# A two-layer graph kernel: window sums of the second layer written by plain DMAs in order instead of added by POOL, and other early loads and clears in the first layer

## The chip, the cores and the metric

The kernel runs on one core of one Trainium2 chip. The metric is the time of one execution on the device in microseconds; the figure for a kernel is the median of several executions.

## The reference, cut to what matters

6250 nodes with 128 features and 200000 edges, sorted by their target `dst`. Two layers follow one another, each with a layer norm and a ReLU ahead of it and a residual sum behind it.

```python
edge_index = jnp.stack([src, dst])
h = jnp.maximum(_layernorm(x), 0.0)
x = x + _L0_gnn_ref(h, bases, comps, alpha, edge_index, edge_type_50)    # relational conv: gathers h[dst], sums over src
h = jnp.maximum(_layernorm(x), 0.0)
x = x + _L1_gnn_ref(h, edge_attr_3, edge_weight, src, dst, 6250, ...)    # senders src, receivers dst

# inside the second layer, for each edge e:
w   = MLP(radial_embedding(edge_weight[e]))                  # 4 x 32 factors, two hidden layers with SiLU
ss, vv = xs[src[e]], xv[src[e]]                              # one row of 128 values gathered
mid = [w0*ss, w3*(vv . Y1)/sqrt(3), w1*ss*Y1, w2*vv]         # 256 values, Y1 = unit vector of edge_attr_3 * sqrt(3)
msg = segment_sum(mid, dst)                                  # the sum that the change is about
out = (msg_s @ W_out0, msg_v @ W_out1) / sqrt(64) / 16
```

## The kernel before

The edges stand in 1568 tiles of 128. Four tiles (`TPS`) make a step, eight steps (`RING`) a pass of a hardware loop: 392 steps (`STEPS`), 49 passes (`PASSES`). Each engine runs its own program, and semaphores order the work. A flag worked out from the edges chooses between a fast and a general branch for each layer; the fast branches run here.

**Ahead of the loops.** SP loads the inputs, transposes on PE bring the edges into columns, degrees are counted by matmuls, and the table `ytab` of the first layer is made and stored. The DRAM tensor `slots` (5 classes of 50 buckets of 1024 rows, a row has 136 values) is cleared where scatters may leave rows unwritten. `clear_slots` (two DMAs, lines 326 and 329) does classes 0 to 2 on SP's queue early on and classes 3 and 4 on ACT's queue right at the start of the first layer's branch. SP then clears `acc1`, stores `ytab` (line 408), loads the edge weights of the first 8 passes (`weights`, line 422, 16 DMAs) and, inside the branch, the first two blocks of types and targets (`tiles`, lines 440 and 441).

**The first layer's loop** (`f0`). In each step PE multiplies a window of 128 rows of `ytab` (SP, line 436, loaded about three steps ahead into four buffers) with the weighted selection `wsum` (line 1553), ACT copies the sums to `msg_out` (line 811), DVE works out the slot of each edge, and POOL scatters the four tiles with four indirect DMAs (`place`, line 626). From pass 10 on, SP loads finished buckets back (line 447), ACT and PE sum them by node (lines 796, 801, 1543) and DVE adds them to `xn`; after the last scatter the last ten groups of buckets are left. SP's queue carries, in one order, the windows, the buckets and every fourth step the next tiles.

**Between the layers.** SP stores `xtab`, the gather table of the second layer (line 504), and then loads the edge weights of passes 8 to 48 with `weights` (16 DMAs, line 422: for each of four quarters of the edges and each of four pieces of 256 edges, 8 partitions x 41 pieces of 1 KB) and two short ones (line 515). DVE waits for all of them in the third step of pass 0 (`bounded`, line 1305).

**The second layer's loop** (`f1`). The edges are cut into four quarters of 98 steps (`QUARTER`). Step `q` of a pass takes four tiles in a row from quarter `q % 4`; so four steps make one sum for each quarter. In each step:

- POOL gathers four tiles of `xtab` rows with four indirect DMAs (`gather`, line 546), up to three steps ahead into four buffers, behind DVE's `mids_ok`.
- PE computes the MLP (`mlp`, lines 1604, 1606 and 1609; `mlp_out`, line 1617), two steps ahead.
- ACT does the two SiLU (lines 860 and 862) and once a pass, in step 4, the radial functions of the next pass (lines 850, 853), for which it loads another function table and then the old one again.
- DVE forms `mid` (lines 1106 to 1118) and the selection `near1` of 32 columns a tile (line 1347), and prepares the next steps (`stage1`, lines 1091 and 1092).
- PE sums the step's four tiles over a window of 32 target rows into 32 of the 128 partitions of a PSUM bank (`window_sums`, line 1632).
- After each fourth step ACT copies the bank to `sum_out` (line 877), and POOL adds its 128 rows of 256 values to the DRAM tensor `acc1` with one indirect DMA that accumulates (line 668). The adds are in one chain: each waits for the one before it. Neighbouring windows share target rows, so the adds must accumulate.

POOL's queue holds, in this order, four gathers a step and after each fourth step the add.

**The end.** `acc1` is loaded, multiplied with the output weights and added to `xn`, which is stored.

## Time and profile before

| | |
|---|---|
| median of 3 runs | 5007.77 us (5001.51 to 5012.08) |
| the profiled execution, its own time | 5022.98 us |
| its span | 5021.2 us |
| busy: PE, DVE, ACT, POOL | 73%, 59%, 37%, 65% |
| mean granted TensorE clock | 0.829 of full speed |
| first layer's scatters | 377 to 2388 us |
| last buckets of the first layer | to about 2610 us |
| table of the second layer | 2610 to 2664 us |
| second layer's gathers | 2668 to 4951 us, with a stall from 2699 to 2757 us |

All times of the profile are from one execution. PE is TensorE's matmuls, PEld its weight loads, DVE VectorE, ACT ScalarE, POOL GpSimd, SPq and ACTq the DMA issues of SyncE and ScalarE. A line like L546 is a line of the kernel. "issue" as a releaser means that the engine waited for nothing that the profile shows. PEclk is the TensorE clock that was granted, as a part of full speed.

### The profile page before, as it was taken

The page shows a single profiled execution, that of the slowest core. Times are in us where ns is not written, and L with a number is a line of the kernel's source. Part 1 is how long each engine was busy: PE and PEld are TensorE (multiplying, and loading weights), DVE is VectorE, ACT ScalarE, POOL GpSimd, SP SyncE. Part 2 cuts the span into 40 slices and gives each one's busy share as a digit, 9 for nine tenths or more (in the row PEclk, how much of TensorE's full clock was granted, in tenths as well). Part 3 has the DMA queues.
Part 4 walks back from the last instruction along what each step waited for, and adds up shares of the span by engine and source line. Part 5 has one row for each costly group of instructions (what it writes and reads, how often), then busy time and mean ns, then how long its engine had stood idle before and what let it go on. Part 6 is the DMA issues. An engine that isn't in the chain of part 4 may idle for free. (4 is left out here: it accounts for less than half of the span.)

```text
span 5021.2 us, 81823 instructions
## 1 busy us (share of the span) xinstructions
PE 3657.1 (73%) x19084; PEld 2399.8 (48%) x19212; DVE 2957.7 (59%) x10828; ACT 1867.0 (37%) x4263; POOL 3283.5 (65%) x3262
## 2 busy tenths in 40 slices
PE   6935556666666666666663888888888888888887
PEld 5813335555555555555552444444444444444445
DVE  8826667777777777777011555555555555555553
ACT  1321115555555555555982222222222222222222
POOL 2007777777777777777002777777777777777773
PEclk7565557787777877777875999999999999999999
DMA  8484335555555555555424222222222222222223
GB/s 294 171 307 132 123 118 184 183 184 183 184 183 184 187 186 189 188 188 186 144 93 70 51 52 52 52 52 52 52 52 52 52 52 52 52 52 52 52 52 103
DMA packets 318238, 608.52 MB, mean 121 GB/s; under 512 B 72810, under 2 KB 186930, under 8 KB 318194
## 3 DMA queue, kind: packets, MB, share of 16 engines
q1 hardware_dynamic: 190674, 356.60, 21.8%
q0 software_dynamic: 114400, 224.75, 15.5%
q10 hardware_dynamic: 13120, 26.70, 1.4%
q14 instruction: 32, 0.26, 0.0%
q8 instruction: 12, 0.20, 0.0%
HBM read 393.11 MB, written 214.68 MB: 121 GB/s over the span
## 5 line engine op out<-in xcount | busy, mean ns | idle before, releaser
L546 POOL DMA_INDIRECT gmem<-xtab,gidx x1568 | 1555.3, 992 | 816.3 <-issue 720.2
L626 POOL DMA_INDIRECT slots<-msg,sidx x1564 | 1534.5, 981 | 671.9 <-issue 438.9
L1632 PE MATMUL bank<-coef_mem 128*32 128x256 f32 x3136 | 883.7, 407 | 0.0
L1106 DVE TENSOR_TENSOR coef_mem<-gmem,st_edge 128x384 f32<-128x384 f32 x392 | 226.4, 578 | 905.0 <-DMA gmem<-xtab,gidx 904.9
L1543 PE MATMUL bank<-arena,gmem 128*128 128x128 f32 x4000 | 669.6, 329 | 85.6 <-ACT gmem L801 82.6
L796 ACT ACTIVATE gmem<-iota,arena 128x128 f32<-128x128 f32 x2000 | 621.5, 390 | 224.2 <-DMA arena<-slots 205.4
L1543 PEld LDWEIGHTS bank<-arena,gmem 128*128 128x128 f32 x4000 | 598.9, 234 | 105.3 <-ACT gmem L801 51.7
L1553 PE MATMUL bank<-coef_mem 128*128 128x128 f32 x3136 | 569.8, 341 | 52.2 <-ACT msg L811 30.3
L811 ACT COPY msg<-bank 128x512 f32<-128x512 f32 x392 | 227.3, 580 | 925.7 <-DMA slots<-msg,sidx 463.2
L1553 PEld LDWEIGHTS bank<-coef_mem 128*128 128x128 f32 x3136 | 520.2, 251 | 60.3 <-issue 59.3
L862 ACT ACTIVATE coef_mem<-bank,b_m 128x256 f32<-128x256 f32 x394 | 187.0, 475 | 956.5 <-PE bank L1609 956.5
L1191 DVE TENSOR_REDUCE dupd<-rk 128x4 f32<-128x200 f32 x393 | 201.0, 512 | 547.4 <-DMA slots<-msg,sidx 537.0
L1632 PEld LDWEIGHTS bank<-coef_mem 128*32 128x32 f32 x3136 | 292.3, 113 | 455.1 <-issue 253.4
L1617 PEld LDWEIGHTS bank<-w_m,coef_mem 128*128 128x128 f32 x3152 | 399.5, 199 | 177.1 <-ACT coef_mem L862 150.5
L1617 PE MATMUL bank<-w_m,coef_mem 128*128 128x128 f32 x3152 | 475.8, 296 | 1.1 <-ACT coef_mem L862 1.1
L1528 PE MATMUL bank<-coef_mem,tab_b 128*128 128x512 bf16 x394 | 189.1, 480 | 375.3 <-DVE coef_mem L1130 374.8
L860 ACT ACTIVATE coef_mem<-bank,b_m 128x256 f32<-128x256 f32 x394 | 186.9, 474 | 675.7 <-PE bank L1604 675.1
L1606 PE MATMUL bank<-b_parts,ones_b 65*128 65x512 bf16 x394 | 158.8, 403 | 360.2 <-DVE coef_mem L1118 359.2
L1609 PE MATMUL bank<-coef_mem,w_m 128*128 128x256 f32 x788 | 301.0, 466 | 72.0 <-ACT coef_mem L860 71.7
L801 ACT ACTIVATE gmem<-gmem,ones 128x768 f32<-128x768 f32 (+1 forms) x350 | 316.5, 904 | 11.3
L1527 PEld LDWEIGHTS bank<-coef_mem,tab_b 128*128 128x128 bf16 x394 | 41.4, 105 | 577.0 <-DVE coef_mem L1130 576.2
L1158 DVE SCALAR_TENSOR_TENSOR coef_mem<-arena,coef_mem,bank 128x512 f32<-128x512 bf16 x393 | 290.1, 738 | 0.3 <-PE bank L1528 0.2
(200 smaller groups left out, 5178.2 us busy)
## 6 DMA issues: line engine op xcount, KB each, us to landing
arena<-slots SPq DMA_DIRECT2D x250, 544.0 KB
arena<-tyb SPq DMA_DIRECT2D x99, 512.0 KB
arena<-dlb SPq DMA_DIRECT2D x99, 512.0 KB
coef_mem<-ytab SPq DMA_DIRECT2D x392, 64.0 KB
gmem<-xtab,gidx POOLq DMA_INDIRECT x1568, 2.5
slots<-msg,sidx POOLq DMA_INDIRECT x1564
slots<-zero SPq DMA_DIRECT2D x2, 11662.0 KB, 41.3
slots<-zero SPq DMA_DIRECT2D x1, 13328.0 KB, 37.9
```

The source lines that it names most:

```text
L546: pool.indirect_dma_start(gat[:, s % slots, i, :], None, tab, IX(ap=gidx[:, s % RING, i:i + 1], axis=0)).then_inc(got[k][s % slots], 16)
L626: pool.indirect_dma_start(slots, IX(ap=sidx[:, q % TPS, i:i + 1], axis=0), msg_out[:, q % TPS, i, :], None).then_inc(sent[q % TPS], 16)
L796: last = nc.scalar.activation(node_hot[:, g % 2, i, :], iota[:, :], ACT.Abs, bias=mbuf[:, k, j, P:P + 1])
L801: nc.scalar.activation(h, h, ACT.Relu, bias=ones[:, 0:1], scale=-1.0).then_inc(F["node_hot_ok"], 1)
L811: C(msg_out[:, q % TPS, :, 0:D], bank[q % 2][:, :].rearrange("p (i x) -> p i x", i=TPS)).then_inc(F["sum_ok"], 1)
L1106: V.tensor_tensor(vdot[:, :, :, :], gv, unit, ALU.mult).then_inc(own, 1)
L1158: V.scalar_tensor_tensor(wsum[:, s % 2, :], dlt[:, b, (s % 4) * TPS * P:(s % 4 + 1) * TPS * P], basecol[:, bass.ds(j * RING + s, 1)], bank ...
L1543: last = T.matmul(bank[4 + k % 2][:, k // 2 * P:(k // 2 + 1) * P], node_hot[:, g % 2, i, :], mbuf[:, k, j, 0:P], start=(j == 0), stop=(j = ...
L1553: last = T.matmul(bank[q % 2][:, i * D:(i + 1) * D], wsum[:, q % 2, i * P:(i + 1) * P], win[:, q % TPS, :], start=True, stop=True)
L1609: T.matmul(bank[6][:, 256:512], w_m1[:, :], hid0, start=True, stop=True).then_inc(S["h1_mm"], 1)
L1617: last = T.matmul(wb[:, i * P:(i + 1) * P], hid1[:, (i % 2) * P:(i % 2 + 1) * P], w_m2[:, i // 2, :], start=False, stop=(i == TPS - 1))
L1632: last = T.matmul(bank[q // 4][WIN * c:WIN * (c + 1), 0:2 * D], near1[:, q % 2, i, :], mid[:, q % 2, i, :], start=(i == 0), stop=(i == TPS ...
```

## The change

In the second layer a step takes one tile from each of the four quarters (a strided slice in `stage1`), so each of the four tiles is summed into its own 32 partitions, and the bank accumulates over four steps. After four steps it holds, as before, one window of 32 rows for each quarter. The windows of a quarter are written in order by plain DMAs that overwrite: SP issues four DMAs of 32 rows for each of the first 95 windows (`PLAIN`, `write_window`). A window's first row may be a row that the window before it has summed as well; a mask `shared`, worked out on POOL ahead of the loops, marks that row, DVE makes a selection `pick_row` from it, and one more matmul per window adds the shared row of the last window's `sum_out` to the bank. The last three windows of each quarter are added by POOL after its last gather, as before. The flag takes in that windows 94 and up don't meet the next quarter's first.

The edge weights are laid out to match, by 32 DMAs with pieces of 128 edges instead of 16 with pieces of 256, and three short ones instead of two. In the first layer the first tiles are loaded early, between the clears; only classes 0 and 1 of `slots` (and the lower half of each class's last bucket) are cleared ahead of the loops; the upper halves of the buckets of classes 2 to 4 are cleared on SP's queue inside the loop, 5 buckets in each of the first 30 passes; ACT clears nothing.

```diff
-FILLED = [512] + [576] * 3 + [512]
+FILLED = [512, 576, 512, 512, 512]
+EARLY_SC = 2
+WINDOWS = QUARTER
+PLAIN = WINDOWS - 3
...
-for c in range(3):
-    clear_slots(sp, c, zeroed)
+def clear_places(row, buckets, low, done):
+    n = (CAP - low) * ROW // P
+    room = slots[bass.ds(row, buckets * CAP), :].rearrange("(h r) x -> h (r x)", h=buckets)
+    sp.dma_start(room[:, low * ROW:].rearrange("h (p x) -> p h x", p=P),
+                 zero[:, 0:n].unsqueeze(1).to_broadcast([P, buckets, n])).then_inc(done, 16)
+def clear_low(c):
+    n = CAP // 2 * ROW // P
+    row = ((c + 1) * BKT - 1) * CAP
+    sp.dma_start(slots[row:row + CAP // 2, :].rearrange("r x -> (r x)").rearrange("(p x) -> p x", p=P), zero[:, 0:n]).then_inc(zeroed, 16)
+def tiles(b, e0):
+    sp.dma_start(tyt[:, b, :], tyb[bass.ds(e0, TYPES)].rearrange("(o e) -> o e", o=1).to_broadcast([P, TYPES])).then_inc(ld_tiles[b], 16)
+    sp.dma_start(dlt[:, b, :], dlb[bass.ds(e0, TYPES)].rearrange("(o e) -> o e", o=1).to_broadcast([P, TYPES])).then_inc(ld_tiles[b], 16)
+clear_places(0, BKT - 1, FILLED[0], zeroed)
+sp.wait_ge(st_rows, 32)
+tiles(0, 0)
+tiles(1, TYPES)
+for c in range(SC):
+    if 0 < c < EARLY_SC:
+        clear_places(c * BKT * CAP, BKT - 1, FILLED[c], zeroed)
+    if c < EARLY_SC:
+        clear_places(((c + 1) * BKT - 1) * CAP, 1, CAP // 2, zeroed)
+    clear_low(c)
...
-def emb_rows(c, m):
-    r = 2 * CENTERS * (m // 2 * 4 + c) + CENTERS * (m % 2)
-    return slice(r, r + CENTERS)
+def emb_part(q, i, p0, n):
+    r = 2 * CENTERS * q + CENTERS * (i // 2)
+    return emb[r:r + CENTERS, p0 * 256:n * 256].rearrange("p (j e) -> p j e", e=256)[:, :, i % 2 * P:(i % 2 + 1) * P]
...
-    for g in range(GROUPS):
-        c, m = g // 4, g % 4
-        e0, n = c * QUARTER * STEP_EDGES, min(p1, PASSES - (c == 3))
-        w = a["edge_weight"][e0 + p0 * 1024:e0 + n * 1024].rearrange("(j m e) -> m j e", m=4, e=256)
-        sp.dma_start(emb[emb_rows(c, m), p0 * 256:n * 256].rearrange("p (j e) -> p j e", e=256),
-                     w[m:m + 1].to_broadcast([CENTERS, n - p0, 256])).then_inc(done, 16)
+    for i in range(TPS):
+        e0, n = i * QUARTER * STEP_EDGES, min(p1, PASSES - (i == TPS - 1))
+        w = a["edge_weight"][e0 + p0 * RING * P:e0 + n * RING * P].rearrange("(j q e) -> q j e", q=RING, e=P)
+        for q in range(RING):
+            sp.dma_start(emb_part(q, i, p0, n), w[q:q + 1].to_broadcast([CENTERS, n - p0, P])).then_inc(done, 16)
...
-def one_pass(j, back, loads):
+def one_pass(j, back, loads, clears):
...
+        if clears and q == RING - 2:
+            clear_places((EARLY_SC * BKT + j * BPP) * CAP, BPP, CAP // 2, zeroed_late)
...
-sp.wait_ge(st_rows, 32)
-tiles(0, 0)
-tiles(1, TYPES)
+LATE = (SC - EARLY_SC) * SC_PASSES
...
-    one_pass(j, False, 2)
-with sp.Fori(SC_PASSES, PASSES - 1) as j:
-    one_pass(j, True, 2)
-one_pass(PASSES - 1, True, 1)
+    one_pass(j, False, 2, True)
+with sp.Fori(SC_PASSES, LATE) as j:
+    one_pass(j, True, 2, True)
+with sp.Fori(LATE, PASSES - 1) as j:
+    one_pass(j, True, 2, False)
+one_pass(PASSES - 1, True, 1, False)
...
-for m in range(2):
-    e0 = EDGES // 1024 * 1024 + m * 256
-    n = min(256, EDGES - e0)
-    sp.dma_start(emb[emb_rows(3, m), (PASSES - 1) * 256:(PASSES - 1) * 256 + n],
+for q in range(3):
+    e0 = EDGES // 1024 * 1024 + q * P
+    n = min(P, EDGES - e0)
+    sp.dma_start(emb_part(q, TPS - 1, PASSES - 1, PASSES)[:, 0, 0:n],
...
-    sp.wait_ge(added["f1"][0], 16 * (QUARTER + ADD_LEAD))
+    F = K["f1"]
+    def write_window(j, h):
+        sp.wait_ge(F["sum_ok"], j * 2 + (h + 1 + LEAD))
+        for c in range(TPS):
+            node = sp.value_load(base_row[0:1, bass.ds(j * 2 + (c * QUARTER + h), 1)], min_val=0, max_val=PAD_NODE)
+            if c == 0:
+                sp.wait_ge(wrote, j * (32 * TPS) + 16 * (TPS * h + LEAD))
+            sp.dma_start(acc1[bass.ds(node, WIN), :], sum_out[WIN * c:WIN * (c + 1), h, 0, :]).then_inc(wrote, 16)
+    with sp.Fori(0, PLAIN // 2) as j:
+        for h in range(2):
+            write_window(j, h)
+    for g in range(PLAIN // 2 * 2, PLAIN):
+        write_window(g // 2, g % 2)
+    sp.wait_ge(added["f1"][0], 16 * (WINDOWS - PLAIN + ADD_LEAD))
...
-G_.tensor_tensor(wgap, wbase[:, QUARTER:], wbase[:, 0:STEPS - QUARTER], ALU.subtract).then_inc(windows_ok, 1)
+link(G_.tensor_tensor(shared[:, 1:], fidx_all[:, 1:], fidx_all[:, 0:QUARTER - 1], ALU.subtract))
+link(G_.tensor_scalar(shared[:, 1:], shared[:, 1:], pcol[:, 5:6], None, ALU.is_equal))
+G_.memset(shared[:, 0:1], 0.0)
+link(G_.memset(shared[:, PLAIN:], 0.0))
+link(G_.tensor_tensor(wgap[:, STEPS - QUARTER:], wbase[:, QUARTER:STEPS:QUARTER], wbase[:, PLAIN - 1:STEPS - QUARTER:QUARTER], ALU.subtract))
+G_.tensor_tensor(wgap[:, 0:STEPS - QUARTER], wbase[:, QUARTER:], wbase[:, 0:STEPS - QUARTER], ALU.subtract).then_inc(windows_ok, 1)
...
-with pool.Fori(0, 3 * SC_PASSES - 1) as j:
-    for q in range(RING):
-        place(j, q)
-pool.wait_ge(zeroed_late, 64)
-with pool.Fori(3 * SC_PASSES - 1, PASSES - 1) as j:
-    for q in range(RING):
-        place(j, q)
+for c in range(SC):
+    if c >= EARLY_SC:
+        pool.wait_ge(zeroed_late, 16 * SC_PASSES * (c + 1 - EARLY_SC))
+    with pool.Fori(max(c * SC_PASSES - 1, 0), min((c + 1) * SC_PASSES, PASSES) - 1) as j:
+        for q in range(RING):
+            place(j, q)
...
-        if q % 4 == 3:
-            h = q // 4
-            pool.wait_ge(F["sum_ok"], j * 2 + (h + 1 + LEAD))
-            pool.wait_ge(added["f1"][0], j * 32 + 16 * (h + ADD_LEAD))
-            pool.sem_inc(F["let_go"], 1)
-            pool.indirect_dma_start(acc1, IX(ap=fidx[:, h:h + 1], axis=0), sum_out[:, h, 0, :], None,
-                                    compute_op=ALU.add).then_inc(added["f1"][0], 16)
...
+pool.wait_ge(wrote, 16 * (TPS * PLAIN + LEAD))
+for n in range(WINDOWS - PLAIN):
+    pool.wait_ge(F["sum_ok"], PLAIN + n + 1 + LEAD)
+    pool.wait_ge(added["f1"][0], 16 * (n + ADD_LEAD))
+    pool.indirect_dma_start(acc1, IX(ap=fidx[:, n:n + 1], axis=0), sum_out[:, (PLAIN + n) % 2, 0, :], None,
+                            compute_op=ALU.add).then_inc(added["f1"][0], 16)
...
-for c in (3, 4):
-    clear_slots(act, c, zeroed_late)
...
-            act.wait_ge(added["f1"][0], j * 32 + 16 * (h - 1 + ADD_LEAD))
+            if isinstance(j, int) and h:
+                act.wait_ge(added["f1"][0], 16 * (1 + ADD_LEAD))
+            else:
+                act.wait_ge(wrote, j * (32 * TPS) + 16 * (TPS * (h - 1) + LEAD))
...
+assert PLAIN == 2 * (PASSES - 1) - 1
+with act.Fori(0, PASSES - 1) as j:
+    one_pass(j)
+one_pass(PASSES - 1)
...
-c0 = (j + s // RING) * (2 * TPS) + (q % 4 * QUARTER + q // 4) * TPS
-V.tensor_copy(st_edge[:, q, :, :], edge[:, bass.ds(c0, TPS), :])
-last = V.tensor_copy(gidx[:, q, :], edge[:, bass.ds(c0, TPS), 0])
+tiles = bass.DynSlice(j * RING + s, TPS, step=STEPS)
+V.tensor_copy(st_edge[:, q, :, :], edge[:, tiles, :])
+last = V.tensor_copy(gidx[:, q, :], edge[:, tiles, 0])
...
+V.tensor_copy(fidx[:, 0:WINDOWS - PLAIN], fidx_all[:, PLAIN:])
...
-            dve.wait_ge(emb_ld2, 16 * (GROUPS + 2))
+            dve.wait_ge(emb_ld2, 16 * (TPS * RING + 3))
...
-hold(dve)
-dve.wait_ge(added["f1"][0], j * 32 + 16 * (h - 1 + ADD_LEAD))
-V.tensor_copy(fidx[:, h:h + 1], fidx_all[:, bass.ds(j * 2 + h, 1)])
+V.scalar_tensor_tensor(pick_row[:, h, :], iota[:, :], cfix[:, 106:107],
+                       shared[:, bass.ds(j * 2 + h, 1)].to_broadcast([P, P]), ALU.is_equal, ALU.mult).then_inc(pick_ok1, 1)
...
-c = q % 4
...
-    last = T.matmul(bank[q // 4][WIN * c:WIN * (c + 1), 0:2 * D], near1[:, q % 2, i, :], mid[:, q % 2, i, :],
-                    start=(i == 0), stop=(i == TPS - 1))
+    last = T.matmul(bank[q // 4][WIN * i:WIN * (i + 1), 0:2 * D], near1[:, q % 2, i, :], mid[:, q % 2, i, :],
+                    start=(q % 4 == 0), stop=False)
+if h and q % 4 == 3:
+    pe.wait_ge(pick_ok1, j * 2 + (q // 4 + 1 + LEAD))
+    pe.wait_ge(F["sum_ok"], j * 2 + (q // 4 + LEAD))
+    last = T.matmul(bank[q // 4][:, 0:2 * D], pick_row[:, q // 4, :], sum_out[:, 1 - q // 4, 0, :], start=False, stop=True)
```

## Rows read from the trace of the kernel before

**Rows 1.** Table by stretches, the second loop: us, busy us by engine, PEclk, DMA share, GB/s.
```profile
2757.00:4951.00 2194.00, 1835.65 (x8150) 933.54 (x8150) 1220.71 (x4511) 570.10 (x1069) 1688.78 (x1641) 0.94 0.21 52
```

**Rows 2.** Groups of POOL in the second loop: count, busy us, mean ns, idle before, releasers.
```profile
L546 POOL DMA_INDIRECT gmem<-xtab,gidx x1544 | 1532.1, 992 | 528.7 <-issue 433.3 <-DVE gidx L1092 82.3 <-ACT msg L877 12.5
L668 POOL DMA_INDIRECT acc<-msg,fidx x97 | 156.7, 1615 | 34.3 <-DVE gidx L1092 17.6 <-issue 16.8
```

**Rows 3.** Timeline of POOL: start us, duration us, what; in brackets idle before.
```profile
2757.53 0.95 POOL L546 DMA_INDIRECT gmem<-xtab,gidx  x1 [58.52 <-DVE gidx L1092]
...
2767.33 1.73 POOL L668 DMA_INDIRECT acc<-msg,fidx  x1 [5.08 <-DVE gidx L1092]
...
3605.59 1.61 POOL L668 DMA_INDIRECT acc<-msg,fidx  x1 [0.30 <-DVE gidx L1092]
3607.51 1.11 POOL L546 DMA_INDIRECT gmem<-xtab,gidx  x1 [0.30 <-issue]
...
4949.84 0.94 POOL L546 DMA_INDIRECT gmem<-xtab,gidx  x1 [0.30 <-issue]
4961.49 1.61 POOL L668 DMA_INDIRECT acc<-msg,fidx  x1 [10.70 <-ACT msg L877]
```

**Rows 4.** Groups of POOL, whole span: the first layer's scatters.
```profile
L626 POOL DMA_INDIRECT slots<-msg,sidx x1564 | 1534.5, 981 | 671.9 <-issue 438.9 <-ACT msg L811 205.2 <-DVE sidx L1194 27.7
```

**Rows 5.** Operations on the tensor slots: duration ns min/median/max, first and last start.
```profile
L329 ACTq DMA_DIRECT2D slots<-zero x2: 34760/35962/37165, 302.1 to 338.4; - x2
```

**Rows 6.** Timeline at the first layer's start: SP, DVE, PE, ACT, POOL.
```profile
302.05 19.53 SPq L422 DMA_DIRECT2D arena<-in_edge_weight  x16
323.80 0.35 SPq L440 DMA_DIRECT2D arena<-tyb  x1
...
327.31 1.63 SPq L441 DMA_DIRECT2D arena<-dlb  x1
330.91 4.73 SPq L436 DMA_DIRECT2D coef_mem<-ytab  x4
...
334.36 0.62 DVE L1130 TENSOR_SCALAR coef_mem<-arena,cfix 128x512 bf16<-128x512 bf16 x2 [35.48 <-DMA arena<-dlb]
...
339.61 2.07 PE L1553 MATMUL bank<-coef_mem 128*128 128x128 f32 x8 [2.04 <-DMA coef_mem<-ytab]
...
375.66 1.07 ACT L811 COPY msg<-bank 128x512 f32<-128x512 f32 x2 [74.33 <-issue]
...
377.20 1.05 POOL L626 DMA_INDIRECT slots<-msg,sidx  x1 [195.49 <-ACT msg L811]
```

**Rows 7.** Timeline between the layers: SP's issues and DVE's wait.
```profile
2664.37 70.75 SPq L422 DMA_DIRECT2D arena<-in_edge_weight  x16
2735.17 4.71 SPq L515 DMA_DIRECT2D arena<-in_edge_weight  x2
...
2753.14 0.29 DVE L1305 TENSOR_SCALAR coef_mem<-arena 128x256 f32 x1 [59.47 <-DMA arena<-in_edge_weight]
```

**Rows 8.** DMA queues from 2670 to 2735 us: packets, MB, share of 16 engines.
```profile
q1 hardware_dynamic: 3902, 3.90, 48.2%
q0 software_dynamic: 768, 1.57, 12.1%
...
arena<-in_edge_weight SPq DMA_DIRECT2D x8, 328.0 KB
```

**Rows 9.** Timeline of PE behind the stall.
```profile
2767.28 0.38 PE L1606 MATMUL bank<-b_parts,ones_b 65*128 65x512 bf16 x1
...
2775.10 0.38 PE L1606 MATMUL bank<-b_parts,ones_b 65*128 65x512 bf16 x1
...
2776.39 0.70 PE L1609 MATMUL bank<-coef_mem,w_m 128*128 128x256 f32 x2
...
2779.43 0.38 PE L1606 MATMUL bank<-b_parts,ones_b 65*128 65x512 bf16 x1
```

**Rows 10.** Groups of PE's weight loads in the second loop.
```profile
L1632 PEld LDWEIGHTS bank<-coef_mem 128*32 128x32 f32 x3112 | 289.9, 113 | 450.9 <-issue 250.3 <-DVE coef_mem L1347 50.3
```

31 lines of the change are left out of this document (13 added, 18 removed).

## The prediction

> **What bounds the kernel now.** I read three views in this order. The table by stretches comes first, because the two layers have different limits: in the loop of the second layer POOL is busy 1689 of 2194 us and PE 1836 [rows 1], so a busy share alone names PE. The groups of POOL settle it: in that loop it does 1544 gathers and 97 adds and nothing else, and what stands before nearly every one is "issue", not another engine [rows 2]. The timeline shows the form of it: 0.30 us idle, a gather of about 0.95 us, 0.30 us idle, the next; an add of 1.61 us stands in the same file, and from its start to the start of the next gather are 1.92 us [rows 3]. POOL's own instructions set the loop's pace. From the first gather behind the stall (2757.53) to the last (4949.84) are 2192.3 us. 97 adds x 1.92 = 186.2 us of that, the first add waited 4.8 us beyond its usual 0.30, and the other 2001.3 us over 1543 intervals are 1.297 us for a gather.
>
> The first layer is the same picture: 1564 scatters of about 0.98 us, whose idle time is the same 0.30 us but for one wait of 195 us before the first of them [rows 4, 6]. So what moves the first scatter moves the end of that loop. Between the layers the chain is SP's: it issues the loads of the edge weights from 2664 to 2740, and DVE stands still for 59 us until they have landed [rows 7].
>
> **The change, part by part.**
>
> *The adds leave POOL's loop.* POOL no longer adds in the loop; three adds stand behind the last gather. Removed: 97 x 1.92 = 186.2 us, and the first add's 4.8 us, in which POOL waited with gathers ready behind it: -191 us. The gathers keep their 1.297 us, since nothing they do is changed. One bound on this: gathers in the loop take 992 ns in the mean, those before the stall about 950 (0.94 to 0.95 in [rows 3]); were that all the adds' doing, 1544 x 0.04 = 62 us more would go. I take none of it: gathers far from an add are lengthened as well. The three late adds: the last of them waits for the last window's sum as the last add does now, and the two before it fall into the 10.7 us in which POOL now waits for that sum [rows 3]: 0.
>
> What is to hide the rest: SP issues four plain writes of 32 rows for each window, one window in four steps, 4 x 4 x 1.297 = 20.8 us. SP has nothing else in its queue there. A window's writes wait for those of the window before; behind them wait SP alone and, a window later, ACT's copy into the same buffer. Until landing takes some 20 us nobody stands; if that cover went, ACT would stop and PE with it.
>
> *The matmul that carries the shared row.* The before has no such product. The nearest row is the hidden layer's, 128x128 weights and 256 f32 columns, 0.70 us [rows 9]; below it is nothing, if it fits into an idle gap. Two in a pass of eight steps are 1.4 us of PE. Where PE runs free it takes 4.33 us for a step (2775.10 to 2779.43), and the one step of a pass in which ACT changes its table takes 7.82 (2767.28 to 2775.10), 3.49 more [rows 9]. So PE needs 8 x 4.33 + 3.49 + 1.4 = 39.5 us for a pass, and POOL 32 x 1.297 = 41.5. It is hidden with 2.0 us to spare: cost 0, but see the rivals. The window sums themselves are as many as before. DVE makes the picking row, a 128x128 operation, in place of a small cast, once in four steps; it is busy 56% of the loop [rows 1]: 0. The strided copy of four tiles into st_edge has the same 24 elements: 0.
>
> *The weights load in 32 DMAs instead of 16.* This is on the chain. Now 328 KB (8 rows x 41 pieces of 1 KB) take 5.3 us each: in 65 us the queue moved 3902 packets with 48.2% of 16 engines, 0.482 x 16 x 65 / 3902 = 0.128 us for 1 KB, which is eight engines always busy, 41 x 0.128 = 5.3 us [rows 8]. After it are 32 DMAs with 41 pieces of 512 B for each row. If time goes by bytes, a piece is 0.064 us and the sum stays 16 x 5.3 = 84 us: +0. If it goes by pieces: +84 us. The gathers beside them move rows of 512 B: 1.57 MB are 3072 rows in 0.121 x 16 x 65 = 126 us, 0.041 us a row, so no piece of 512 B has to cost 0.128 [rows 8]. I stay near the end that goes by bytes, with an estimated 0.010 us more for a piece: 32 x 41 x 0.010 = +13 us.
>
> *The start of the first layer.* ACT issued two pairs of clears, 34.8 and 37.2 us for the large ones, and only then copied the first sums, at 375.66, 34 us after PE had them (339.61 + 2.07) [rows 5, 6]. POOL's first scatter stands 1.54 us behind, at 377.20. The change takes the clears off ACT and loads the first tiles long before, so DVE's wait of 35 us until 334.36 goes too. What is late next is SP: the early weights (302.05, 19.5 us for 16 DMAs), then 9.3 us to the first window at 330.91, of which 5.1 are the four tile loads (323.80 to 328.94) that move away [rows 6]. After: 32 DMAs of half the bytes, by the price above 19.5 + 32 x 8 x 0.010 = 22 us; 4.2 us to the first window; its landing now takes 8.7 us (to 339.61) beside the clears, at the least nothing, and I take half, 4.4; 2.07 us of PE, 1.54 to the scatter: 302.05 + 22 + 4.2 + 4.4 + 2.07 + 1.54 = 336.3. That is -41 us. Ends: no landing time -45; the early weights by pieces -23.
>
> *Clears inside the loop.* 30 clears of 1.39 MB go into SP's queue, one a pass, behind the seventh window and ahead of the eighth and of the tiles. The large clear of a class (49 buckets) took at most 37.2 us [rows 5], so five buckets take up to 3.8. Windows are asked for about three steps (15 us) ahead, and that hides it: 0. Without that cover it would be 30 x 3.8 = 114 us. The fewer clears ahead of the loop, and POOL's four small operations for the shared-row mask, lie in the 195 us for which POOL waits there: 0.
>
> **Sum.** -191 + 13 - 41 = -219 us on the profiled execution's 5022.98: 4804. The median of the runs is 15.2 us (0.3%) below that execution, so I forecast 4804 x 5007.77 / 5022.98 = 4790 us. Under 0.2% (10 us) this kernel's runs, 5001.51 to 5012.08, can't be told from no change.
>
> **Rivals.**
> 1. *Pieces, not bytes, set the weight loads.* For it: 0.128 us for 1 KB is slow, as if something fixed were in it; against it, 0.041 us for a gathered row. +84 in place of +13, and the start gains 23 in place of 41: 4790 + 71 + 18 = 4879.
> 2. *PE becomes the bound.* For it: the mean granted clock in the loop is 0.94 [rows 1]; if the free step that I took from a stretch at full clock ran at 0.92, a pass is 34.64/0.92 + 3.49 + 1.4/0.92 = 42.7 us, 1.2 over POOL's 41.5, x 48.25 passes = +58: 4848. Against it: part of the slow stretch already lies in the 3.49.
> 3. *The clears in the loop aren't hidden.* +114: 4904. Against it: only 1.39 MB at a time.
> 4. *The loop doesn't speed up*, because gathers are held by something that "issue" hides. 4790 + 191 = 4981. Against it: 1.92 us passed at every add, and gathers came at once after it.
> 5. *Slower than before: weight loads of PE come into the open.* Each window sum now takes another group of 32 columns than the product before it. A load takes 113 ns and lies beside the product today [rows 10]. If all eight of a step stood alone, a step is 4.33 + 0.90, a pass 8 x 5.23 + 3.49 + 1.4 = 46.7, 5.2 over POOL's: +251, 5041. It decides from 219/48.25 = 4.5 us a pass, that is with 2.0 to spare from 0.10 us a load. Against it: nothing in the row speaks of such a wait.
>
> **How the numbers follow.** Forecast 67 in 100, rival 1 12, rival 2 11, rival 3 4, rival 4 3, rival 5 3. The first five are all faster: 0.96 with their edges; 0.01 within 0.2%; 0.03 slower. Around the forecast the bounds are -13 (bytes), -4 (no landing) and some -20 for shorter gathers: 4755. Upward the range takes in rival 2 and most of the way to rival 1: 4870. Left out are some 6 of rival 1, rivals 3 to 5, and a few below.
>
> **What would show it.** POOL: no adds between gathers, pitch 1.29 to 1.30, some 2000 us from restart to last gather; a longer pitch with "mids" (DVE) as releaser is rival 2 or 5, told apart by the step of PE where it runs free. SP: 32 weight loads in 84 to 100 us (170 is rival 1). First scatter at 332 to 345. In the first layer scatters at 1.28 us throughout; gaps once a pass are rival 3. The forecast fails if PE's free step is above 4.9 us or if the writes of a window land later than 20 us.

## The result, and the profile after

The changed kernel takes 4720.66 us in the median of 4 runs (4717.71 to 4727.48), the kernel before 5009.93 us beside it (4 runs, 5001.51 to 5013.77): a ratio of 0.9427 (95% interval 0.941 to 0.9443). The forecast was 4790 us, in a range from 4755 to 4870: the direction held, and the time lies 34 us below the range. The profiled execution took 4718.42 us with a span of 4716.6, so between the two profiled executions 304.6 us went. By stages (the first and last row of each, before and after):

| stage | before | after | difference | forecast |
|---|---|---|---|---|
| start to first scatter | 377.2 | 321.7 | -55.5 | -41 |
| first to last of 1564 scatters | 2010.0 | 1996.9 | -13.1 | 0 |
| last scatter to first late weight load | 277.2 | 280.7 | +3.5 | 0 |
| first late weight load to DVE's restart | 88.8 | 77.2 | -11.6 | +13 |
| first gather behind the stall to last gather | 2192.3 | 1963.8 | -228.5 | -191 |

The rest is within 1 us. All the terms that were off by more than 10 us were off in the same direction.

The second loop after, in the table by stretches (columns as in [rows 1]):

```profile
2680.00:4645.00 1965.00, 1533.92 (x8342) 798.05 (x8342) 1208.77 (x4509) 568.98 (x1068) 1494.09 (x1544) 0.96 0.23 58
```

The group of POOL's gathers in it, in answer to [rows 2]; adds have no row there any more:

```profile
L580 POOL DMA_INDIRECT gmem<-xtab,gidx x1544 | 1494.7, 968 | 519.5 <-issue 457.2 <-DVE gidx L1133 62.0 <-DVE coef_mem L1159 0.3
```

The timeline of POOL, in answer to [rows 3]:

```profile
2680.90 0.94 POOL L580 DMA_INDIRECT gmem<-xtab,gidx  x1 [49.49 <-DVE gidx L1133]
2682.15 0.94 POOL L580 DMA_INDIRECT gmem<-xtab,gidx  x1 [0.30 <-issue]
...
4644.68 0.96 POOL L580 DMA_INDIRECT gmem<-xtab,gidx  x1 [0.30 <-issue]
4645.94 1.63 POOL L710 DMA_INDIRECT acc<-msg,fidx  x1 [0.30 <-issue]
4651.77 1.57 POOL L710 DMA_INDIRECT acc<-msg,fidx  x1 [4.21 <-issue]
4657.65 1.55 POOL L710 DMA_INDIRECT acc<-msg,fidx  x1 [4.31 <-DMA acc<-msg,fidx]
```

POOL still sets the pace: 0.30 us, a gather, 0.30 us, and no longer gap than that. From 2680.90 to 4644.68 a gather takes 1963.8 / 1543 = 1.273 us. The mean of a gather is 968 ns, against 992. The three adds at the end cost what the one cost before (71.9 us from the last gather to the end, 71.4 before).

The scatters' group, in answer to [rows 4]; then the operations on slots (shortest, median and longest, first and last start), in answer to [rows 5]: the clears have gone from ACT to SP, 30 of them into the loop.

```profile
L665 POOL DMA_INDIRECT slots<-msg,sidx x1564 | 1521.3, 973 | 643.2 <-issue 444.9 <-ACT msg L845 173.3 <-DVE sidx L1235 25.0
```

```profile
L395 SPq DMA_DIRECT2D slots<-zero x34: 406/407/34345, 52.8 to 1512.3; - x34
```

The first layer's start, then the stop between the layers (timelines, in answer to [rows 6, 7]):

```profile
302.75 11.16 SPq L443 DMA_DIRECT2D arena<-in_edge_weight  x32
...
316.09 4.16 SPq L456 DMA_DIRECT2D coef_mem<-ytab  x4
...
318.08 2.07 PE L1593 MATMUL bank<-coef_mem 128*128 128x128 f32 x8 [14.65 <-DMA coef_mem<-ytab]
...
320.19 0.58 ACT L845 COPY msg<-bank 128x512 f32<-128x512 f32 x1 [18.15 <-PE bank L1593]
...
321.71 1.05 POOL L665 DMA_INDIRECT slots<-msg,sidx  x1 [166.60 <-ACT msg L845]
```

```profile
2599.31 69.32 SPq L443 DMA_DIRECT2D arena<-in_edge_weight  x32
2668.68 2.14 SPq L534 DMA_DIRECT2D arena<-in_edge_weight  x3
...
2676.51 0.29 DVE L1346 TENSOR_SCALAR coef_mem<-arena 128x256 f32 x1 [51.77 <-DMA arena<-in_edge_weight]
```

In the second, 32 transfers are through SP a little sooner than 16 were. The DMA queues from 2605 to 2668 us, in answer to [rows 8], give 0.528 x 16 x 63 / 8992 = 0.059 us for a piece of 512 B, where the forecast had 0.074:

```profile
q1 hardware_dynamic: 8992, 4.50, 52.8%
```

PE behind the stall, in answer to [rows 9]: a step without the added product from 2695.91 to 2699.47, 3.56 us where it was 4.33; one with it to 2706.94, 3.91.

```profile
2695.91 0.38 PE L1646 MATMUL bank<-b_parts,ones_b 65*128 65x512 bf16 x1
...
2699.47 0.38 PE L1646 MATMUL bank<-b_parts,ones_b 65*128 65x512 bf16 x1
...
2703.03 0.38 PE L1646 MATMUL bank<-b_parts,ones_b 65*128 65x512 bf16 x1
...
2706.94 0.38 PE L1646 MATMUL bank<-b_parts,ones_b 65*128 65x512 bf16 x1
```

### The profile page after: what moved, and what is told of

Read it like the earlier page. It is cut to its first block and busy times, and to the rows that moved or that the text cites. A ratio compares the mean times of both kernels' runs of the same rounds, so it can differ in the third digit from the quotient of the medians.

```text
span 4716.6 us, 85042 instructions
## 1 busy us (share of the span) xinstructions
PE 3318.5 (70%) x19280; PEld 2225.1 (47%) x19408; DVE 2944.6 (62%) x10829; ACT 1866.4 (40%) x4263; POOL 3082.7 (65%) x3172
## 5 line engine op out<-in xcount | busy, mean ns | idle before, releaser
L580 POOL DMA_INDIRECT gmem<-xtab,gidx x1568 | 1517.8, 968 | 808.3 <-issue 745.7
L1593 PE MATMUL bank<-coef_mem 128*128 128x128 f32 x3136 | 538.7, 327 | 73.5 <-DMA coef_mem<-ytab 62.6
L1593 PEld LDWEIGHTS bank<-coef_mem 128*128 128x128 f32 x3136 | 489.7, 238 | 81.2 <-issue 75.8
L1671 PE MATMUL bank<-coef_mem 128*32 128x256 f32 x3136 | 507.8, 403 | 0.0
L1657 PEld LDWEIGHTS bank<-w_m,coef_mem 128*128 128x128 f32 x3152 | 416.0, 202 | 160.4 <-ACT coef_mem L896 154.9
L1649 PE MATMUL bank<-coef_mem,w_m 128*128 128x256 f32 x788 | 285.7, 445 | 65.2 <-ACT coef_mem L894 64.9
L1646 PEld LDWEIGHTS bank<-b_parts,ones_b 65*128 65x128 bf16 x394 | 38.8, 98 | 564.8 <-DVE coef_mem L1159 562.2
```

The costliest lines, as they stand in the source:

```text
L580: pool.indirect_dma_start(gat[:, s % slots, i, :], None, tab, IX(ap=gidx[:, s % RING, i:i + 1], axis=0)).then_inc(got[k][s % slots], 16)
L1593: last = T.matmul(bank[q % 2][:, i * D:(i + 1) * D], wsum[:, q % 2, i * P:(i + 1) * P], win[:, q % TPS, :], start=True, stop=True)
L1649: T.matmul(bank[6][:, 256:512], w_m1[:, :], hid0, start=True, stop=True).then_inc(S["h1_mm"], 1)
L1657: last = T.matmul(wb[:, i * P:(i + 1) * P], hid1[:, (i % 2) * P:(i % 2 + 1) * P], w_m2[:, i // 2, :], start=False, stop=(i == TPS - 1))
L1671: last = T.matmul(bank[q // 4][WIN * i:WIN * (i + 1), 0:2 * D], near1[:, q % 2, i, :], mid[:, q % 2, i, :], start=(q % 4 == 0), stop=False)
```

## The experiments

What each profile showed, in us but for the means in ns. "Weights" is from the first late load's issue to DVE's restart, "loop" from the first to the last of the 1544 gathers. All are single profiled executions; names with b_ start from the kernel before, with a_ from the one after. The means are taken from the timelines' rounded durations and can stand 1 or 2 ns from a group's own. a_wait_late has its own paragraph below.

| kernel | time | first scatter | scatter, ns | weights | loop | gather, ns |
|---|---|---|---|---|---|---|
| before | 5022.98 | 377.2 | 981 | 88.8 | 2192 | 991 |
| after | 4718.42 | 321.7 | 973 | 77.2 | 1964 | 967 |
| b_no_adds | 4816.6 | 377.3 | 980 | 91.3 | 1983 | 979 |
| b_strided | 5008.2 | 377.1 | 983 | 89.6 | 2175 | 982 |
| a_contig | 4715.5 | 322.8 | 972 | 75.2 | 1968 | 970 |
| a_one_group | 4726.4 | 322.9 | 973 | 83.4 | 1967 | 968 |
| b_sp_clears | 4983.7 | 342.0 | 983 | 93.9 | 2180 | 984 |
| a_late_tiles | 4728.7 | 329.2 | 972 | 79.9 | 1966 | 968 |
| b_start | 4951.4 | 320.1 | 982 | 92.1 | 2172 | 980 |
| b_half_passes | 5005.2 | 378.8 | 981 | 90.5 | 2174 | 979 |
| b_half_pieces | 5013.3 | 377.1 | 981 | 102.4 | 2170 | 976 |
| b_order | 5001.5 | 378.1 | 982 | 86.0 | 2173 | 978 |
| a_order | 4736.3 | 323.4 | 973 | 95.2 | 1964 | 967 |
| b_pad | 5016.0 | 378.7 | 983 | 94.2 | 2175 | 979 |
| b_sems | 5019.9 | 377.2 | 983 | 95.3 | 2176 | 983 |
| b_loops | 5007.1 | 377.4 | 982 | 94.0 | 2170 | 976 |
| b_prep | 5003.1 | 377.9 | 974 | 94.3 | 2176 | 980 |
| b_main | 4773.3 | 379.0 | 974 | 78.2 | 1961 | 965 |
| b_copies | 4814.1 | 377.4 | 983 | 89.2 | 1978 | 976 |

One reading ahead of all: the ten kernels of b_ that keep the adds in the loop have loops of 2170 to 2180 us, 2174 in the mean. The 2192.3 us from which the prediction worked are that one execution's own, by some 18 us; its gathers took 991 ns in the mean, those of the ten 976 to 984.

### The adds, the copies and the column groups

**b_no_adds** takes the adds out of POOL's loop, with the waits on them; one stays behind it.

```diff
-                            pool.wait_ge(F["sum_ok"], j * 2 + (h + 1 + LEAD))
-                            pool.wait_ge(added["f1"][0], j * 32 + 16 * (h + ADD_LEAD))
-                            pool.sem_inc(F["let_go"], 1)
-                            pool.indirect_dma_start(acc1, IX(ap=fidx[:, h:h + 1], axis=0), sum_out[:, h, 0, :], None,
```

> The kernel before, with the 97 adds of the second layer's loop left out (only the last window is added, so the second layer's sums are missing). After the change a gather takes 967 ns in the mean against 991 before, and that made the loop 37 us shorter than I had summed. Theory A: the adds did it. An add of 1.92 us shifts POOL's gathers against DVE's operations, and some then end beside an operation that lengthens them; without adds the phase stays and gathers take about 967 ns, the loop from the stall to the last gather is 1964 to 1970 us. Rival B: the contiguous copies of four tiles on DVE lengthen the gathers; they are still here, so gathers stay at 991 ns and the loop takes 2001 us.

The gathers of this kernel in its loop (the groups of POOL):

```profile
L546 POOL DMA_INDIRECT gmem<-xtab,gidx x1544 | 1513.4, 980 | 533.0 <-issue 455.9 <-DVE gidx L1087 76.2 <-DVE coef_mem L1113 0.9
```

The loop is 2174 - 1983 = 191 us shorter, the term of the prediction. Another count gives the same: in the kernel before and in the ten others with adds, the loop holds 190 to 192 us beyond its gathers and the 0.305 us ahead of each, in b_no_adds none. The mean of a gather, 980 ns, is neither the theory's 967 nor the rival's 991; it is that of the old kernels with adds. But this mean hides two changes that cancel. An add and the four gathers behind it, in b_prep (a kernel with adds, described below), and then the four gathers in the same place of a window in b_no_adds:

```profile
3597.24 1.62 POOL L677 DMA_INDIRECT acc<-msg,fidx  x1 [0.30 <-DVE gidx L1101]
3599.17 0.99 POOL L550 DMA_INDIRECT gmem<-xtab,gidx  x1 [0.31 <-issue]
3600.46 1.21 POOL L550 DMA_INDIRECT gmem<-xtab,gidx  x1 [0.30 <-issue]
3601.98 0.95 POOL L550 DMA_INDIRECT gmem<-xtab,gidx  x1 [0.31 <-DVE gidx L1101]
3603.23 0.95 POOL L550 DMA_INDIRECT gmem<-xtab,gidx  x1 [0.30 <-issue]
```

```profile
3610.43 0.95 POOL L546 DMA_INDIRECT gmem<-xtab,gidx  x1 [0.30 <-DVE gidx L1087]
3611.69 0.95 POOL L546 DMA_INDIRECT gmem<-xtab,gidx  x1 [0.30 <-issue]
3612.95 0.95 POOL L546 DMA_INDIRECT gmem<-xtab,gidx  x1 [0.31 <-issue]
3614.20 1.05 POOL L546 DMA_INDIRECT gmem<-xtab,gidx  x1 [0.30 <-issue]
```

Over the loops of the ten kernels with adds, the first two gathers behind an add take 0.99 and 1.20 us in the mean, and the four together 4.09 us (in the profile before 1.02 and 1.12, and there the second gather of the other steps is long as well, 1.01 to 1.09). The four in that place take 3.91 us in b_no_adds and 3.88 in the six kernels of the new kind in the table. So the adds do lengthen the gathers behind them, by 17 to 21 us in the loop. In b_no_adds the other twelve gathers of each window take 11.77 us in place of 11.60, which takes the 17 us back: there an ordinary gather has 952 ns in the median, against 944 to 947 in every kernel with adds and every one of the new kind. Why it is longer there is open, and so is whether an add itself acts on the gathers behind it or the shift of POOL's queue that it brings.

**b_strided** and **a_contig** exchange the two forms of the copy that picks four tiles:

```diff
-                V.tensor_copy(st_edge[:, q, :, :], edge[:, bass.ds(c0, TPS), :])
+                tiles = bass.DynSlice(j * RING + s, TPS, step=STEPS)
+                V.tensor_copy(st_edge[:, q, :, :], edge[:, tiles, :])
```

> The kernel before with the strided copies of the change (a step takes tiles from four quarters, so the sums go to wrong rows), adds kept. Theory A (the adds shift the phase): gathers stay at about 990 ns, the loop at 2190 us. Rival B (the form of the copies): gathers fall to 967 ns, the loop to 2155 us.

> The changed kernel with the contiguous copies of before (sums go to wrong rows), adds still off POOL's loop. Theory A: gathers stay at 967 ns, the loop at 1964 us. Rival B: gathers go back to 991 ns, the loop to 2001 us.

982 and 970 ns, each as in the other kernels of its kind: neither the copy's form nor which rows a gather fetches makes the difference.

**a_one_group** lets the four tiles of a step sum into one group of 32 columns, as the kernel before did:

```diff
-                        last = T.matmul(bank[q // 4][WIN * i:WIN * (i + 1), 0:2 * D], near1[:, q % 2, i, :], mid[:, q % 2, i, :],
-                                        start=(q % 4 == 0), stop=False)
+                        c = q % 4
+                        last = T.matmul(bank[q // 4][WIN * c:WIN * (c + 1), 0:2 * D], near1[:, q % 2, i, :], mid[:, q % 2, i, :],
+                                        start=(i == 0), stop=False)
```

> The changed kernel with all four tiles of a step summed into one group of 32 columns, as before, so the products can't lie beside one another (sums go to wrong rows). In the changed kernel PE is busy 1542 us of the loop against 1836, and the window sums' busy time fell from 884 to 508 us. Theory E: products into different column groups run side by side, and POOL sets the pace either way: here the window sums take about 880 us again, PE's free step is 4.3 us or more, and the loop stays near 1964 us, within 10. Rival: PE was kept off the bound only by this; then the loop gets 20 to 60 us longer, with gathers waiting for DVE.

The groups of PE in the second loop, of the kernel after and then of this one:

```profile
L1671 PE MATMUL bank<-coef_mem 128*32 128x256 f32 x3104 | 501.9, 403 | 0.0
```

```profile
L1672 PE MATMUL bank<-coef_mem 128*32 128x256 f32 x3092 | 820.0, 388 | 0.0
```

A product takes about as long in both (403 and 388 ns), but in four column groups they lie over one another more: 502 us of busy time in place of 820. The free step is 3.56 us with four groups and 4.33 with one (in the timeline of this kernel from 2710.28 to 2714.61). That agrees with the Trainium skill ("TensorEngine Tiling (Array Packing)", Key Properties), by which different tiles run their products in parallel. In the time it is worth nothing here: the loop is 1967 us, since POOL sets it either way.

### The start of the first layer

**b_sp_clears** lets SP issue all five classes' clears ahead of the loop and ACT none; the tiles stay late. **a_late_tiles** moves the first tiles of the kernel after back to the loop. **b_start** is the kernel before with the first layer's part of the change alone.

```diff
-            for c in range(3):
+            for c in range(SC):
                 clear_slots(sp, c, zeroed)
...
-                for c in (3, 4):
-                    clear_slots(act, c, zeroed_late)
```

> The kernel before with all five classes cleared early on SP's queue and none on ACT's; tiles still loaded late. Theory: the clears on ACT kept its first copy to 375.66 us and slowed SP's early weights (19.5 us for 16 DMAs) and the landing of the first window. Without them the first scatter comes at about 332 us, set by SP (weights about 11 us, tile loads about 5 us, then the window), where the changed kernel has 321.7; the execution gets 45 us shorter. Rival: the late tile loads set the start, and it stays after 340 us. A second question: a scatter took 981 ns in the mean before and 973 after. If that came from the clears' queue on ACT, it is 973 here too; if from something else in the change, it stays at 981.

> The changed kernel with the first tiles loaded where they were before, behind the early weights. Theory: what the early loading itself is worth is the four loads' place in SP's queue and their landing ahead of the first window: the first scatter comes 7 to 12 us later than 321.7, and the execution gets longer by that. Rival: nothing, as DVE has time; then it stays within 2 us.

> The kernel before with the first layer's part of the change alone: clears split and moved into the loop on SP, none on ACT, early tiles, POOL's loop in five; the second layer as before. Start: first scatter about 332 us (the early weights in 16 pieces and not 32, else as after at 322), against 377 before. Theory (something in this part makes the 10 ns): scatters 972 to 973 ns and gathers 967 to 969. Rival (it comes with the second layer's part): scatters 980 to 983, gathers 976 to 984. Time about 4965, by the theory 4940.

The timeline of b_start, SP's queue and POOL:

```profile
301.64 5.58 SPq L440 DMA_DIRECT2D arena<-in_edge_weight  x16
309.46 4.14 SPq L454 DMA_DIRECT2D coef_mem<-ytab  x4
320.13 1.05 POOL L643 DMA_INDIRECT slots<-msg,sidx  x1 [165.43 <-ACT msg L824]
```

16 early loads take 5.58 us here and 32 take 11.16 in the kernel after: 0.35 us each in both, whatever their bytes. The 19.53 us before were held up by ACT's clears: with them gone, b_sp_clears has 5.58 too, and with them kept, the 32 loads of b_main (the complement of b_start, below) take 31.48. Taking the clears off ACT is worth 35.2 us alone (342.0); the tiles are worth 7.5 (329.2 to 321.7). The doubled number of early loads costs nothing to speak of: with 16 of them the first scatter starts 1.6 us sooner. The other 12.8 lie between b_sp_clears, with every clear ahead of the loop, and a_late_tiles. In b_sp_clears SP's early loads start only at 314.29 us, 10.4 later than in a_late_tiles; that its first scatter came 10 us behind the expected 332 fits this, and the rest was not followed. b_start came in 12 us ahead of its expected 332. In b_start and in the kernel after the scatters of the loop go on at their pitch while the 30 clears are issued.

### The late weight loads

**b_half_passes** cuts each late load in two by passes (twice the transfers, pieces of 1 KB), **b_half_pieces** in two by edges (twice the transfers, pieces of 512 B), both in the old order of rows.

```diff
+                    for a0, a1 in ((0, k), (k, n - p0)):
+                        sp.dma_start(emb[emb_rows(c, m), (p0 + a0) * 256:(p0 + a1) * 256].rearrange("p (j e) -> p j e", e=256),
+                                     w[m:m + 1, a0:a1].to_broadcast([CENTERS, a1 - a0, 256])).then_inc(done, 16)
```

```diff
+                    for x in range(2):
+                        sp.dma_start(emb[emb_rows(c, m), p0 * 256:n * 256].rearrange("p (j e) -> p j e", e=256)[:, :, x * P:(x + 1) * P],
+                                     w[m:m + 1, :, x * P:(x + 1) * P].to_broadcast([CENTERS, n - p0, P])).then_inc(done, 16)
```

> The kernel before with each of the 16 late weight loads split in two by passes: 32 DMAs, pieces of 1 KB as before. The time from the first issue to DVE's restart was 88.8 us before and 77.2 after the change. Theory C: time goes by bytes, and what got shorter is the landing of the last DMAs behind the last issue (13.4 us before, 5.7 after), because half-size DMAs leave less in flight: here about 77 us as well. Rival D: the piece of 512 B is cheaper than half a piece of 1 KB; then it stays at 86 to 89 us here.

> The kernel before with each late weight load split in two by pieces: 32 DMAs with pieces of 512 B, in the layout of before. Theory C and rival D both expect about 77 us from the first issue to DVE's restart; 88 or more would put the gain on the new layout's order of rows instead.

90.5 and 102.4 us. More transfers change nothing. Smaller pieces cost 13.6 us over the 88.8 of the profile before, and 7 us over the slowest of the old kernels with whole loads (88.8 to 95.3), near the +13 of the prediction. So something else in the new layout more than pays it back. **b_order** gives the old layout the new order of rows (0, 16, ... 112, then 8, 24, ... 120), and **a_order** takes that order from the new layout: two halves of the same rows, then the rows beside them.

```diff
-                for g in range(GROUPS):
-                    c, m = g // 4, g % 4
+                for m, c in [(m, c) for x in range(2) for b in range(2) for m in [x + 2 * b] for c in range(4)]:
```

```diff
-                for i in range(TPS):
+                for q in range(RING):
+                    for i in range(TPS):
```

> The kernel before, its 16 weight transfers issued in another order, so that one after another goes to rows 0, 16, 32 ... 112 and then 8, 24 ... 120, as the new layout's do; sizes and pieces as before. Theory (the order of rows is what made the late loads quicker): from the first late issue to the restart of the loop about 77 us, as after, against 88.8 before. Rival (the size of the pieces or the number of transfers): 88 to 94. Everything else as before: gathers 976 to 991 ns, scatters 980 to 983 ns, time 5000 or 5012.

> The kernel after with its 32 weight transfers issued in another order: the two halves of the same rows one after another, then the next rows 8 on, as the pieces of the kernel before would be. Theory (the order of rows is what made the late loads quicker): from the first late issue to the restart about 95 to 102 us, against 77.2, time 4740. Rival (the order does not matter): 75 to 83 us, time 4720.

SP's queue and DVE's restart in a_order, beside those of the kernel after above:

```profile
2599.05 86.28 SPq L443 DMA_DIRECT2D arena<-in_edge_weight  x32
2685.37 2.99 SPq L534 DMA_DIRECT2D arena<-in_edge_weight  x3
2694.28 0.29 DVE L1346 TENSOR_SCALAR coef_mem<-arena 128x256 f32 x1 [65.42 <-DMA arena<-in_edge_weight]
```

The same 32 transfers, in another order only, take 95.2 us in place of 77.2 (75.2 to 83.4 in the five kernels with that order). Their queue from 2605 to 2668 us, and that of b_half_pieces from 2670 to 2735:

```profile
q1 hardware_dynamic: 6542, 3.27, 53.4%
```

```profile
q1 hardware_dynamic: 6720, 3.36, 52.7%
```

That is 0.534 x 16 x 63 / 6542 = 0.082 us a piece against 0.059 in the kernel after (0.058 to 0.068 in the five), at the same share of busy engines. a_order, like b_order, also changes which parts of `edge_weight` are read one after another, a rival to the order of rows. b_half_pieces settles it: it reads the same pieces in the same sequence as the kernel after, in transfers of the same size, and differs in the rows that they go to; 0.527 x 16 x 65 / 6720 = 0.082 us a piece and 102.4 us. In pieces of 1 KB the order is worth less: 86.0 us against 88.8 to 95.3 in the kernels of the old order, a smaller gain than the 77 us that the theory expected of b_order, and from one run. So the order of rows is shown to be the cause in the new layout; why it acts more on small pieces stays open.

The rule that the prediction weighed ("SBUF - State Buffer", Door 1: The DMA port swizzle, in the Trainium skill) counts the ports that one transfer's partitions reach. By it alone the order makes no difference and bytes count; here the same bytes took from 75 to 102 us. If one carries it over to neighbours in the queue, rows 0 and 32 share their ports and rows 0, 8, 64 and 72 have ports of their own: in pieces of 1 KB the old order would then be the better one, and b_order shows the other way, by 2.8 us and more; with half pieces, where two transfers in a row go to the same rows, it has the right sign.

**a_wait_late** lets DVE wait for the late weights only in the pass that first reads them:

```diff
-                            dve.wait_ge(emb_ld2, 16 * (TPS * RING + 3))
...
+                with dve.Fori(0, EARLY - 1) as j:
+                    one_pass(j)
+                dve.wait_ge(emb_ld2, 16 * (TPS * RING + 3))
+                with dve.Fori(EARLY - 1, PASSES) as j:
+                    one_pass(j)
```

> The changed kernel, where DVE waits for the late weights in pass 7, which needs them first, and not in pass 0. In the changed kernel DVE stands 51.8 us and POOL 49.5 us for them. Theory: the loop runs on behind the table's store, POOL gathers without the pause, and the execution gets 45 to 50 us shorter, about 4672 us. Rival: ACT or SP takes the place of that wait, as SP still issues the loads until 2671 us and only then the first window's writes, and ACT's third window waits for them: then 10 to 30 us of it come back.

4679.53 us in the median of 4 runs (4669.61 to 4687.06), a ratio of 0.9338 (0.9323 to 0.9354) to the kernel before: faster than both, by 41 us of medians against the one after, whose four runs all lie above these. The theory expected 45 to 50, so its rival got little back. The timeline of POOL at the point where the others stop:

```profile
2598.28 1.00 POOL L580 DMA_INDIRECT gmem<-xtab,gidx  x1 [280.15 <-issue]
2599.58 0.96 POOL L580 DMA_INDIRECT gmem<-xtab,gidx  x1 [0.31 <-issue]
```

From here no gather starts more than 3.3 us after the one before; the kernel after stops for 50.4 us (2630.47 to 2680.90). The loads themselves are no shorter (73.8 us of issue against 69.3); only nobody waits.

### Ten nanoseconds on POOL's transfers

The table shows two families: scatters of 980 to 983 ns in kernels of the old kind and 972 to 974 in the new, gathers of 976 to 984 (991 in the profile before) and 965 to 970. Over some 3100 transfers that is 13 us in the first layer and 15 to 20 in the second. The two differ in kind. The ordinary scatter is shorter: the median is 967 to 971 ns in the first family and 958 in the second. A gather's median is 944 to 947 in both, except the 952 above; there the mean falls because the long gathers behind the adds are gone. Five guesses, made from the means, are each the kernel before with one thing added: **b_pad** shifts all later addresses, **b_sems** the numbers of the semaphores, **b_loops** POOL's code from the first loop on, **b_prep** has POOL's added preparation, **b_copies** five plain copies in that place (without the loop's adds).

```diff
+        shared = sb("shared", [P, QUARTER])
```

```diff
+        wrote, pick_ok1 = sem("wrote"), sem("pick_ok1")
```

```diff
+                for c in range(SC):
+                    if c == 3:
+                        pool.wait_ge(zeroed_late, 64)
+                    with pool.Fori(max(c * SC_PASSES - 1, 0), min((c + 1) * SC_PASSES, PASSES) - 1) as j:
```

```diff
+            link(G_.tensor_tensor(shared[:, 1:], fidx_all[:, 1:], fidx_all[:, 0:QUARTER - 1], ALU.subtract))
+            link(G_.tensor_scalar(shared[:, 1:], shared[:, 1:], pcol[:, 5:6], None, ALU.is_equal))
+            G_.memset(shared[:, 0:1], 0.0)
+            link(G_.memset(shared[:, PLAIN:], 0.0))
+            link(G_.tensor_tensor(wgap[:, STEPS - QUARTER:], wbase[:, QUARTER:STEPS:QUARTER], wbase[:, PLAIN - 1:STEPS - QUARTER:QUARTER], ALU.subtract))
```

```diff
+            for n in range(3):
+                link(G_.tensor_copy(shared[:, :], fidx_all[:, :]))
+            G_.tensor_copy(shared[:, 0:1], fidx_all[:, 0:1])
+            link(G_.tensor_copy(shared[:, 1:], fidx_all[:, 1:]))
```

> The kernel before with one unused tensor of 98 columns put in the same place of SBUF as the change puts its mask; nothing else differs. A scatter took 968 ns in the median before and 958 after, and none of the first layer's scatter code was changed. Theory: the tensors behind it, the scatter's rows of indices among them, lie at other addresses, and that makes the 10 ns: then the median is 958 here and the first layer 15 us shorter. Rival: it isn't the address; then 968 stays.

> The kernel before with two semaphores more, declared where the change declares its own and used by nothing. Theory (the numbers of the semaphores make the 10 ns that every indirect transfer on POOL is shorter after the change): scatters 972 to 973 ns, gathers 967 to 969, time 4980. Rival (something else in the program): scatters 980 to 983, gathers 976 to 984, time 5010.

> The kernel before with POOL's loop over the first layer's scatters written as five loops of a fifth each, as after, instead of two. Theory (where POOL's code lies makes the 10 ns): scatters 972 to 973 ns and, as the second layer's code moves too, gathers 967 to 969, time 4980. Rival: scatters 980 to 983, gathers 976 to 984, time 5010.

> The kernel before with POOL's added preparation alone (three tensor operations and two fills more on POOL before the first layer, their results used only in the check for dense windows). Theory (what POOL has run before decides how long its indirect transfers take): scatters 972 to 973 ns, gathers 967 to 969, time 4980. Rival: scatters 980 to 983, gathers 976 to 984, time 5010.

> The kernel before without the loop's adds (as in the first experiment: the sums of all but two windows reach no memory) and with five plain copies into an unused tensor on POOL, where the change has its five added instructions of preparation. Theory P (where POOL's code lies sets the length of the transfers): scatters 972 to 974 ns as with the preparation itself, and, with the gathers' loop now both without adds and moved, gathers 965 to 969 ns and a loop of about 1965 us. Rival K (it is the kinds or the results of the added instructions): scatters 980 to 983. Rival G (the gathers' 12 ns come with something else of the second layer's part): gathers 976 to 980, loop 1978 to 1983. Time 4790 by P in both, 4803 with the scatters alone, 4816 by neither.

**b_main** is the kernel after without the first layer's part, the complement of b_start:

> The kernel after without the first layer's part: clears on SP and ACT, tiles late, POOL's loop in two, as before; the second layer as after. First scatter about 377 to 385 us. Theory (the 10 ns come with the second layer's part): scatters 972 to 973 ns, gathers 967 to 969, loop 1966. Rival (first layer's part): scatters 980 to 983, gathers 977 to 984, loop 1980. Late weights 75 to 83 us from issue to restart either way. Time about 4775, by the rival 4800.

The scatters' group of b_prep, and that of b_copies:

```profile
L635 POOL DMA_INDIRECT slots<-msg,sidx x1564 | 1522.4, 973 | 672.8 <-issue 441.8 <-ACT msg L820 201.1 <-DVE sidx L1203 29.9
```

```profile
L631 POOL DMA_INDIRECT slots<-msg,sidx x1564 | 1536.2, 982 | 672.1 <-issue 433.8 <-ACT msg L812 207.8 <-DVE sidx L1194 30.5
```

The preparation alone makes the scatters as short as after; as many other instructions in its place do not. That excludes the number of instructions ahead of the loop, and addresses, semaphores, the split loop and ACT's queue (b_sp_clears, 983) with it. What about the added preparation does it, its kinds of operation or what it writes, is open; its five instructions were not tried singly.

The gathers are another matter: b_prep has 980 ns, b_no_adds 979, b_copies 976, b_main 965. Their shortening comes with the second layer's part and not with the preparation. The lengthening behind the adds, shown above, accounts for it: 4.09 us for four gathers in place of 3.88, some 20 us in the loop, while the other twelve of a window stay at 11.60 and 11.62. b_no_adds and b_copies lose that lengthening too (3.91 and 3.92 us) but have the ordinary gather of 952 ns; what causes that one was not tried.

## Why the prediction was right or wrong, point by point

- **What bounds the kernel: right.** POOL's own instructions set the pace before and after; no wait took the adds' place.
- **"The adds leave POOL's loop", -191: right for what it named.** b_no_adds has 191 us. The rest of the -228.5 is the profiled execution's own 18 us and about 20 us of shorter gathers. The step "the gathers keep their 1.297 us, since nothing they do is changed" failed, at 1.273: the two gathers behind each add took 0.99 and 1.20 us, and about 0.95 once the adds were gone. The prediction had the right bound in hand, lengthening by the adds of up to 62 us, and took none of it because gathers far from an add are long as well. That is true (the fourth gather of most steps takes 1.00 to 1.03 us with adds and without) but only half: the row [rows 3] of 1.11 us right behind an add pointed to the other half, some 20 us. The 0.94 and 0.95 us that it quotes for gathers ahead of the stall stand behind the stall in [rows 3].
- **"The weights load in 32 DMAs", +13: wrong, it came to -11.6.** The price for halved pieces was about right in the sum (b_half_pieces: 7 to 13.6), with 0.082 us a piece where the forecast had 0.074. Not seen was that the new layout also changes which rows follow one another in the queue, and that this is worth more: 18 us between the kernel after and a_order, 25 between it and b_half_pieces, at 0.059 us a piece against 0.082. My lower end for this term was 0; no reason excluded a gain.
- **"The start of the first layer", -41: right in its chain, mis-sized.** It measured -55.5. The early loads took 11.16 us, not 22, because I scaled a length that ACT's clears had stretched, in a step that takes those clears away (beside the clears, 32 loads take 31.48 us in b_main, so the scaling failed there too). From their end to the first window were 2.2 us (forecast 4.2), from its issue to PE 2.0 (forecast 4.4). The last two links held: 2.07 us, and 1.52 from ACT's copy to the scatter where the forecast had 1.54.
- **The scatters' 13 us** had no term at all. The preparation on POOL, which the prediction put at 0 because POOL waits there anyway, brought them (b_prep); how it does so is open.
- **The costs at nothing held.** The added product takes 0.35 us, not 0.70. The clears in the loop, the plain writes (one issue of four every four steps) and the three late adds are hidden.
- **The rivals.** 1 fell: its price by pieces does not fit 0.059 us. 2 and 5 fell together. The sums in four column groups overlap, so a pass of PE is now near 8 x 3.56 + 2.5 + 0.7 = 31.7 us (2.5 is the excess of the step from 2689.86 to 2695.91), 9 under POOL's 32 x 1.273 = 40.7. Even a_one_group, with 8 x 4.33 + 3.7 + 0.9 = 39.2, stays below, the sum that the prediction had as 39.5, so 2 falls without the overlap too. 3 fell: no scatter of the loop waits more than 0.32 us, 1.278 us from one to the next. 4 fell with the loop of b_no_adds.
- **The range.** Its low end allowed 35 us below the forecast, from two bounds and some shorter gathers. The four terms that missed gave 14.5 + 13.1 + 24.6 + 37.5 = 89.7 us together, of which some 15 only the profiled executions show (304.6 us between them, 289.3 between the medians).

## What to carry to other kernels

A duration that is read beside work which the change removes is not the duration after it: find the nearest row where the neighbour is absent (here 0.35 us an issue, not 1.2). A mean over all instructions of a group can hide two changes that cancel: sort them by their place in the loop before a cause is dropped. When a layout changes, cost the order in which transfers follow one another as well as their number and size, and let its bound reach below zero. And when a wait on a load is left in the chain, ask first when the data is read: moving the wait gave 41 us, more than any tuning of the load.
